# Reordering the prologue of a modulated self-attention kernel, and moving its last output through another buffer

**Profile.** The page is one execution under the profiler, slowest core; times in us unless marked ns, Lnnn a source line. Parts: engine busy times, 40 slices in busy tenths (PEclk is TensorE's granted clock), DMA queues, the critical chain, the costliest instruction groups (busy, mean ns, idle before and its releaser), DMA issues.

```text
span 135.8 us, 5477 instructions
## 1 busy us (share of the span) xinstructions
PE 110.9 (82%) x2328; PEld 80.0 (59%) x2328; DVE 81.1 (60%) x140; ACT 78.2 (58%) x123; POOL 78.8 (58%) x98
## 2 busy tenths in 40 slices
PE   0589995867499884969976997999969999998690
PEld 0554641333364744566565876888958898876560
DVE  5785577861899596439665246949834653354022
ACT  7913449668588494538952892996957558400000
POOL 8508206986197974249357708979949367394000
PEclk9999999999999997799997799999999999999868
DMA  4999645799865599549999996957999909738972
GB/s 116 351 400 420 241 117 133 183 249 231 170 147 123 127 202 331 130 104 276 266 207 286 293 175 170 310 150 185 284 327 292 319 29 247 243 105 174 396 281 81
DMA packets 25019, 30.11 MB, mean 222 GB/s; under 512 B 2736, under 2 KB 19888, under 8 KB 25008
## 3 DMA queue, kind: packets, MB, share of 16 engines
q1 hardware_dynamic: 20448, 24.07, 59.2%
q0 software_dynamic: 1536, 4.33, 14.1%
q10 hardware_dynamic: 3024, 1.57, 4.6%
HBM read 8.73 MB, written 7.86 MB: 122 GB/s over the span
## 4 chain that ended last, share of the span: by engine, by line
PE 46%; ACT 7%; issue 6%; ACTq 3%; DMA 2%; DVE 0%; DVEq 0%
PE proj L311 20%; PE banks L338 10%; PE score L322 8%; ACT k_side L648 3%; PE turned L328 3%; PE banks L328 3%; DMA xs<-mixed 2%; ACT a_stat L637 2%; ACTq L171 2%; PE proj L303 1%; ACT kT L613 1%; ACTq L181 1%; ACT attn L630 1%; DVE xT L499 0%; DVEq L49 0%
## 5 line engine op out<-in xcount | busy, mean ns | idle before, releaser
L311 PE MATMUL proj<-xs,wo 128*128 128x256 f32 x128 | 32.8, 407 | 4.0 <-issue 2.1
L303 PE MATMUL proj<-xs,wT 128*128 128x512 f32 x64 | 31.7, 633 | 3.6 <-ACT kT L613 3.2
L311 PEld LDWEIGHTS proj<-xs,wo 128*128 128x128 f32 x128 | 25.0, 203 | 8.4 <-issue 2.7
L546 POOL COPY k_turn<-k_flat 128x1024 f32<-128x1024 f32 x8 | 16.6, 2078 | 15.5 <-DMA k_flat<-kT 12.6
L322 PE MATMUL score<-k_quad,k_side 128*32 128x64 f32 x1024 | 18.4, 225 | 7.1 <-issue 4.6
L303 PEld LDWEIGHTS proj<-xs,wT 128*128 128x128 f32 x64 | 12.0, 203 | 16.0 <-issue 15.6
L338 PEld LDWEIGHTS banks<-v_quad,a_stat 128*32 128x32 f32 x1024 | 16.4, 111 | 8.5 <-ACT a_stat L637 7.8
L322 PEld LDWEIGHTS score<-k_quad,k_side 128*32 128x32 f32 x1024 | 16.2, 114 | 8.8 <-issue 6.2
L485 DVE RECIPROCAL inv_sum<-banks 128x32 f32<-128x32 f32 x16 | 5.7, 354 | 23.0 <-PE banks L338 23.0
L648 ACT ACTIVATE k_side<-k_turn,par 128x1024 f32<-128x1024 f32 x16 | 17.5, 1145 | 3.1 <-issue 3.1
L338 PE MATMUL banks<-v_quad,a_stat 128*32 128x68 f32 x1024 | 19.1, 227 | 0.1
(11 more groups left out here) (38 smaller groups left out, 93.5 us busy)
## 6 DMA issues: line engine op xcount, KB each, us to landing
xT<-x_in SPq DMA_DIRECT2D x8, 512.0 KB, 7.4
o_scratch<-mixed SPq DMA_DIRECT2D x7, 512.0 KB, 4.7
xs<-o_scratch SPq DMA_DIRECT2D x7, 512.0 KB, 6.2
y<-xT SPq DMA_DIRECT2D x7, 512.0 KB, 6.0
k_flat<-kT SPq DMA_DIRECT2D x48, 64.0 KB, 3.5
v_quad<-v_flat SPq DMA_DIRECT2D x16, 136.0 KB, 4.3
v_quad<-v_flat POOLq DMA_DIRECT2D x16, 136.0 KB, 3.7
k_quad<-k_turn SPq DMA_DIRECT2D x16, 128.0 KB, 4.6
```

What stands on the lines that cost most here:

```text
L303: last = pe.matmul(proj[c][:], wT[:, 0, i, c * P:(c + 1) * P], xs[:, n, i], start=(i == 0), stop=(i == CH - 1))
L311: last = pe.matmul(o_of_batch(proj[c][:], b), wo[:, n, b, i, c * P:(c + 1) * P], values.rearrange("p (s t) k -> p t s k", t=2), start=(i = ...
L546: pool.tensor_copy(k_turn[u % 2][:], k_flat[u % CBUF][:].rearrange("p h r -> p r h")).then_inc(k_turn_ready, 1)
```

**Timings so far.**

| | us |
|---|---|
| median of 3 runs | 139.53 (137.6 to 140.31) |
| profiled execution, its own time | 137.96 |
| its span in the profile | 135.8 |
| TensorE matmul busy | 110.9 (82%) |
| VectorE busy | 81.1 (60%) |
| ScalarE busy | 78.2 (58%) |
| GpSimd busy | 78.8 (58%) |
| one key side on ScalarE (L648, mean of 16) | 1.145 |

**Computes.**

```python
def modulated_linear(x, s, aff_w, aff_b, w, b):
    style = s @ aff_w.T + aff_b
    w_mod = w[None, :, :] * style[:, None, :]
    demod = rsqrt(sum(w_mod * w_mod, axis=2) + EPS)
    w_mod = w_mod * demod[:, :, None]
    return einsum('bni,boi->bno', x, w_mod) + b

kx = modulated_linear(x, s, k_aff_w, k_aff_b, k_w, k_b).reshape(B, N, H, D)
scores = einsum('bnhd,bnjd->bnhj', kx, kx) / sqrt(D)
A = softmax(scores, axis=-1)
out = einsum('bnhj,bnjd->bnhd', A, kx).reshape(B, N, F)
return x + modulated_linear(out, s, o_aff_w, o_aff_b, o_w, o_b)
```

**Change tried.** The masked key sides of units 0 and 1 are made on VectorE. For units 0 and 1 two of the eight key runs are issued by GpSimd, so that SyncE issues four. The output side's style sum and variance sum on TensorE come after the projections of units 1 and 2, the square root on ScalarE after the third unit's evacuation, and the demodulation of the output side on VectorE after `scale_x(3)`, ahead of `turn_v(0)`. The first x arrives as two DMAs and is scaled and projected half by half. `exponent(0)` comes ahead of ScalarE's key runs of unit 4. The last output goes into the key buffer `kT` of unit 7, once that unit's key runs have left it, instead of into `xs`.

```diff
@@ line 26 of before
 ACT_RUNS = 2
+POOL_RUNS = 2
+POOL_UNITS = 2
 OBUF = 2
@@ line 100 of before
-        oT = [o_rows(xs[:, n]) for n in range(OBUF)]
+        oT = [o_rows(xs[:, n]) for n in range(OBUF)] + [kT[:, LAST % KBUF]]
@@ line 138 of before
         k_projected = [sem(f"k_projected{c}") for c in range(CH)]
+        x_first_loaded, xs_first = sem("x_first_loaded"), sem("xs_first")
+        k_flat_pool = [sem(f"k_flat_pool{u}") for u in range(POOL_UNITS)]
         k_flat_loaded = [sem(f"k_flat_loaded{u}") for u in range(UNITS)]
@@ line 151 of before
         o_loaded = [sem(f"o_loaded{n}") for n in range(OBUF)]
+        last_o_loaded = sem("last_o_loaded")
         wo_ready = [sem(f"wo_ready{n}") for n in range(OBUF)]
@@ line 166 of before
             queue.wait_ge(mix_read, STEPS + 1)
-            wait_o_free(queue, LAST)
+            queue.wait_ge(k_flat_loaded[LAST], 16 * GROUPS)
             for v in groups:
-                queue.dma_start(oT[LAST % OBUF][:, v].rearrange("p c r -> p (c r)"),
-                                mixed[HEADS * v:HEADS * (v + 1), LAST % 2].rearrange("p d b e k -> p (d b e k)")).then_inc(o_loaded[LAST % OBUF], 16)
-
-        def move_k(queue, u, groups):
+                queue.dma_start(oT[OBUF][:, v].rearrange("p c r -> p (c r)"),
+                                mixed[HEADS * v:HEADS * (v + 1), LAST % 2].rearrange("p d b e k -> p (d b e k)")).then_inc(last_o_loaded, 16)
+        def sync_runs(u):
+            return range(GROUPS - ACT_RUNS - (POOL_RUNS if u < POOL_UNITS else 0))
+        POOL_PART, ACT_PART = range(GROUPS - ACT_RUNS - POOL_RUNS, GROUPS - ACT_RUNS), range(GROUPS - ACT_RUNS, GROUPS)
+        def wait_k_flat(engine, u):
+            if u < POOL_UNITS:
+                engine.wait_ge(k_flat_pool[u], 16 * POOL_RUNS)
+                engine.wait_ge(k_flat_loaded[u], 16 * (GROUPS - POOL_RUNS))
+            else:
+                engine.wait_ge(k_flat_loaded[u], 16 * GROUPS)
+        def move_k(queue, u, groups, loaded):
             for c in range(CH):
@@ line 179 of before
                 queue.dma_start(k_flat[u % CBUF][DIM * g:DIM * (g + 1)].rearrange("p h r -> p (h r)"),
-                                kT[:, u % KBUF, g].rearrange("p c r -> p (c r)")).then_inc(k_flat_loaded[u], 16)
+                                kT[:, u % KBUF, g].rearrange("p c r -> p (c r)")).then_inc(loaded[u], 16)
@@ line 216 of before
         def wait_o(engine, u):
-            engine.wait_ge(o_loaded[u % OBUF], 16 * (u // OBUF + (GROUPS if u == LAST else 1)))
+            if u < LAST:
+                engine.wait_ge(o_loaded[u % OBUF], 16 * (u // OBUF + 1))
+            else:
+                engine.wait_ge(last_o_loaded, 16 * GROUPS)
@@ line 249 of before
             load_w(0)
-            load_x(0)
+            sp.dma_start(xT[:, 0, 0], x[0, :, 0]).then_inc(x_first_loaded, 16)
+            sp.dma_start(xT[:, 0, 1], x[0, :, 1]).then_inc(x_loaded[0], 16)
             sp.dma_start(par[:, head:], params[:, head:]).then_inc(ident_loaded, 16)
                 load_x(u)
-            move_k(sp, 0, range(GROUPS - ACT_RUNS))
+            move_k(sp, 0, sync_runs(0), k_flat_loaded)
             for u in range(1, UNITS - LATE):
-                move_k(sp, u, range(GROUPS - ACT_RUNS))
+                move_k(sp, u, sync_runs(u), k_flat_loaded)
                 if u - 1 < NBUF:
@@ line 271 of before
                 if u < LATE:
-                    move_k(sp, UNITS - LATE + u, range(GROUPS - ACT_RUNS))
+                    move_k(sp, UNITS - LATE + u, sync_runs(UNITS - LATE + u), k_flat_loaded)
                 if u > 3:
@@ line 298 of before
-            def project(n, c):
+            def project(n, c, first=False):
                 for i in range(CH):
+                    if first and i == 1:
+                        pe.wait_ge(xs_ready, 1)
                     last = pe.matmul(proj[c][:], wT[:, 0, i, c * P:(c + 1) * P], xs[:, n, i],
-            def finish(n, c):
+            def finish(n, c, tile):
                 for b in range(BPU):
                     for i in range(CH):
-                        values = oT[n][:, :, i, RUN // BPU * b:RUN // BPU * (b + 1)]
+                        values = tile[:, :, i, RUN // BPU * b:RUN // BPU * (b + 1)]
                         last = pe.matmul(o_of_batch(proj[c][:], b), wo[:, n, b, i, c * P:(c + 1) * P],
@@ line 349 of before
                 for c in range(CH):
-                    pe.wait_ge(xs_ready, u + 1)
+                    if u == 0 and c == 0:
+                        pe.wait_ge(xs_first, 1)
+                    else:
+                        pe.wait_ge(xs_ready, u + 1)
                     if u > 0:
                         pe.wait_ge(proj_read[c], u)
-                    project(u % 2, c)
-                    if u == 0 and c == 0:
-                        pe.wait_ge(ident_loaded, 16)
-                        sum_style(1)
-                    if u == 0 and c == 1:
-                        sum_var(1)
+                    project(u % 2, c, first=(u == 0 and c == 0))
+                if u == 1:
+                    pe.wait_ge(ident_loaded, 16)
+                    sum_style(1)
+                if u == 2:
+                    sum_var(1)
             pe.wait_ge(k_side_ready, 1)
@@ line 403 of before
                             pe.wait_ge(wo_ready[1 - n], finished[n])
-                        finish(1 - n, beta)
+                        finish(1 - n, beta, oT[1 - n])
@@ line 416 of before
                     pe.wait_ge(proj_read[c], UNITS + u)
-                    finish(u % 2, c)
+                    finish(u % 2, c, oT[u % OBUF if u < LAST else OBUF])
@@ line 446 of before
+            def scale_half(u, i):
+                for b in range(BPU):
+                    tokens = xT[:, u, i].rearrange("p (v b k q) -> p b q v k", v=GROUPS, b=BPU, q=QUADS)[:, b]
+                    keys = xs[:, u % 2, i].rearrange("p (q b v k) -> p b q v k", v=GROUPS, b=BPU, q=QUADS)[:, b]
+                    last = dve.tensor_scalar(keys, tokens,
+                                             style[:, 0, i, BPU * u + b:BPU * u + b + 1], None, ALU.mult)
+                return last
             def scale_x(u):
                         dve.wait_ge(k_projected[c], u - 1)
-                for i in range(CH):
-                    for b in range(BPU):
-                        tokens = xT[:, u, i].rearrange("p (v b k q) -> p b q v k", v=GROUPS, b=BPU, q=QUADS)[:, b]
-                        keys = xs[:, u % 2, i].rearrange("p (q b v k) -> p b q v k", v=GROUPS, b=BPU, q=QUADS)[:, b]
-                        last = dve.tensor_scalar(keys, tokens,
-                                                 style[:, 0, i, BPU * u + b:BPU * u + b + 1], None, ALU.mult)
-                last.then_inc(xs_ready, 1)
+                scale_half(u, 0)
+                scale_half(u, 1).then_inc(xs_ready, 1)
+            def spread_side(u):
+                dve.wait_ge(k_turn_ready, u + 1)
+                for b in range(2):
+                    last = dve.tensor_scalar(k_side[u][:, :, b], k_turn[u][:], side_mask[:, b:b + 1], None, ALU.mult)
+                last.then_inc(k_side_ready, 1)
             def turn_v(u):
-                dve.wait_ge(k_flat_loaded[u], 16 * GROUPS)
+                wait_k_flat(dve, u)
                 if u > 1:
@@ line 507 of before
             square_w(0)
-            scale_x(0)
+            dve.wait_ge(x_first_loaded, 16)
+            scale_half(0, 0).then_inc(xs_first, 1)
+            dve.wait_ge(x_loaded[0], 16)
+            scale_half(0, 1).then_inc(xs_ready, 1)
             demodulation(0)
             scale_x(1)
-            styles(1)
             square_w(1)
             scale_x(2)
+            styles(1)
+            scale_x(3)
             demodulation(1)
-            scale_x(3)
             turn_v(0)
             scale_x(4)
+            spread_side(0)
             turn_v(1)
             scale_x(5)
+            spread_side(1)
             center(0)
@@ line 539 of before
             def turn_k(u):
-                pool.wait_ge(k_flat_loaded[u], 16 * GROUPS)
+                wait_k_flat(pool, u)
                 if u > 1:
@@ line 553 of before
                 pool.wait_ge(proj_read[c], UNITS + u + 1)
-                pool.wait_ge(x_loaded[u], 16)
                 pool.tensor_tensor(xT[:, u, c], xT[:, u, c], y_part[:, c], ALU.add).then_inc(y_added[c], 1)
@@ line 569 of before
                 pool.memset(k_quad[1][:, q], 0.0).then_inc(k_quad_zeroed[1], 1)
+            for u in range(POOL_UNITS):
+                move_k(pool, u, POOL_PART, k_flat_pool)
             for u in range(NBUF):
@@ line 606 of before
                 if u >= KBUF:
-                    act.wait_ge(k_flat_loaded[u - KBUF], 16 * GROUPS)
+                    wait_k_flat(act, u - KBUF)
                 k_groups = kT[:, u % KBUF, :, c].rearrange("p (q b) r -> p b q r", b=BPU)
@@ line 642 of before
                 act.wait_ge(k_turn_ready, u + 1)
+                act.wait_ge(k_side_ready, u)
```

(22 more changed lines are left out.)

**After the run.** The kernel now needs 2.1% more time.

| | before | changed |
|---|---|---|
| median, us | 138.88 (136.09 to 140.96, 10 runs) | 141.78 (139.19 to 142.87, 10 runs) |
| profiled execution, us | 137.96 | 142.73 |
| its span, us | 135.8 | 140.7 |
| TensorE busy, us | 110.9 | 112.8 |
| VectorE busy, us | 81.1 | 92.8 |

The changed kernel is slower: ratio 1.0206, 95% interval 1.0124 to 1.0289. Whether it is slower by more than 2% is not settled, as 1.02 lies inside the interval. Executions of one kernel spread by several us here, in a faster and a slower state; the ratio compares the faster ones, and both traces of the changed kernel (the second is in the last experiment) are of slower ones.

What follows compares the result with a forecast made beforehand. TensorE was taken to bound the loop, with VectorE's order and SyncE's queue deciding its first steps. 139.5 - 3.0 (end) + 1.6 (prologue) = 138.1 us, between 135.0 and 141.3.

Steps and rivals of the forecast that it cites:

- 3.0 us won at the end: Final projections: last output's DMA starts about 2.5 us earlier, 1.92 us wait goes, last projection about 1.7 us shorter.
- 1.6 us lost in the prologue: Before the loop fills: late values, late unit 2 keys and VectorE's key sides, partly offset by ScalarE and SyncE.
- the output side's demodulation would end at 25 us: Prologue: it waits for late variance sum and square root; unit 0's values then start 3.5 us later.
- unit 2's key runs would start near 29 us: SyncE's queue: they sit behind the load of unit 0's values, starting near 29 instead of 26.91 us.
- the scores of unit 2 at 52.90 us: TensorE: they came only after the 46.83 us `k_quad` load in SyncE's back-to-back queue.
- the contention that was feared with unit 6's load: End: some of the last output's gain may go to contention with unit 6's load; 3.0 us counted.
- VectorE's added work: Ahead of the first row maximum: four key sides, some 4.6 us at 1.145 us each, against 3.97 us idle.
- The prediction's rival: Prologue delays add some 5 us, the end returns only 1.92 us: about 142.6 us; slower by over 2% given 0.20.

Runs made afterwards that it cites:

- the last experiment: Kernel before with only the output side's style work late, 140.5 us; beside it the unedited changed kernel again, 142.01 us, and the kernel before, 140.18 us.

**Why the prediction was wrong.**

The forecast was 138.1 us, a small gain, as the sum of 3.0 us won at the end and 1.6 us lost in the prologue. Measured were 141.78 us against 138.88; the ratio of the two kernels is 1.0206 (1.0124 to 1.0289), a loss.

**The main cause.** One VectorE instruction, the last of the four that scale unit 5's x, lasted 7.2 us instead of 0.4, because GpSimd computed without a gap beside it (weight scaling, a key copy, weight scaling: 34.72 to 41.29). The softmax's first row maximum stood behind it in VectorE's program and came at 42.78 us instead of 33.27; TensorE idled 6.6 us behind it, had its 1.2 GHz level granted from 40 to 50 us (0.73 of full clock between 30 and 45 us, 1.00 before) and reached the final projections 8.6 us later. With GpSimd's weight scaling moved out of that stretch and no other edit, the four instructions took 1.45 us, the row maximum came at 38.03, the final projections 6.5 us earlier, and the kernel took 136.31 us (134.65 to 136.76). The 2.1 us by which the final projections were then still late are also what the late style work alone shows in its trace.

**What brought the two together.** Before, the scaling of unit 5 ran at 27.3 us: GpSimd's key copy beside it ended at 27.97, and behind the copy GpSimd only issued DMAs. The late demodulation of the output side moved unit 0's values from 21.36 to 24.85, the scaling of unit 4 was held by a key copy (3.49 instead of 1.50 us), and a key side took 1.4 us; so unit 5's scaling began at 33.3. With the style work back at its early place the kernel took 133.96 us (130.7 to 137.15), with the key sides back on ScalarE 136.7 us (135.49 to 140.51), with the late style work as the only change 140.5 us beside 140.18 for the kernel before. All of the prologue's changes without the late style work cost nothing that shows: 133.96 us against 134.34 for the kernel before with only the new last buffer, and final projections at 114.64 against 117.14 us. The late style work alone made the traced execution's span 3.3 us longer (139.1 against 135.8), which its times, with ranges of 5 us and more, neither confirm nor exclude. Together they cost some 7 us (141.78 against 133.96 and 134.34; they did not run beside each other, so this is a rough figure). The hold grew with what was added to the late style work: four scalings of 4.02 us with it alone, 5.99 with all but the key sides on VectorE, 8.24 with everything.

**The steps that held.** That the output side's demodulation would end at 25 us and unit 0's values start there (24.85). That unit 2's key runs would start near 29 us in SyncE's queue (28.04), though that queue set at most a small part of the loss: with the values still late and the weight scaling moved away the kernel took 136.31 us. The prediction also put the scores of unit 2 at 52.90 us behind that queue; their row names ScalarE's key side as what ended TensorE's wait of 2.46 us. That the end would gain: 3.0 us were counted for a hole that closes and a last projection at the full clock; the traces show 3.6 us with the whole change and 3.2 us with the buffer alone, and the contention that was feared with unit 6's load did not show.

**The step that failed.** The prologue's loss was put at 1.6 us, a figure with no working; up to the final projections the trace shows 8.6 us, and 6.5 of them went with GpSimd's weight scaling moved away. The forecast counted VectorE's added work as four key sides of 1.145 us, ScalarE's duration, against 3.97 us of idle time. The key sides were cheaper than that, 0.74 us each on VectorE. What the term left out was that instructions already there get longer where they land: 6.2 us more on unit 5's scaling (8.24 against 2.00) and 2.0 us more on unit 4's. The trace before the change already had the sign of it, unread: four scalings lasted 3.67 us at 36.53 beside GpSimd's key copy at 36.97, and 1.50 us at 23.26. The prediction's rival was told with a time of 142.6 us, near what came, but as a sum of late values, key sides and late keys with a gain of only 1.92 us at the end, and without the hold: that its figure was near is luck.

**Who waits for whom.** The long holds meet the same picture: a VectorE `tensor_scalar` from SBUF to SBUF waits while GpSimd computes on SBUF. The transposes (1.98 us beside a key copy on GpSimd at 21.36 before the change, 1.92 without one) and row maxima (0.68 us beside weight scaling in the run with key sides on ScalarE) do not. Not every such meeting is a hold of VectorE: with the weight scaling moved away, four scalings at 41.36 took 1.56 us, and the key copy that began beside their end, at 42.47, took 2.48 us, against 1.91 at 28.03 in the changed kernel. The Trainium skill, "SBUF — State Buffer", section "Who interferes with whom", states that VectorE in a 2-port mode and GpSimd share a port pair as an exclusive lock, that whoever issues first has it for the whole instruction while the other fully blocks, and names `tensor_scalar` as an op that can take it and `tensor_reduce` as one that cannot. These traces agree on which instructions wait, but not that the wait is for one instruction: 7.2 us for a 0.4 us instruction spanned nine of GpSimd's (four of weight scaling, a copy, four of weight scaling). The Trainium skill, "VectorE: DVE Perf Modes", section "Mode 2×_2P", states that fp32 `tensor_scalar` runs at two results a cycle there; the 0.74 us for the 1024 elements of a key side fit that, against 0.69 us for 512 elements of the `tensor_tensor` subtraction. That the scaling itself runs in this mode (0.44 us for 256 elements) no run here shows, so the shared pair as the reason of the hold is argued; that GpSimd's compute is what holds is shown.

**What stays open.** Why the hold ends after two of GpSimd's operations in the run with key sides on ScalarE (36.9 us) and after three in the changed kernel was not tried. A hold of unit 7's scaling inside the loop (5.53 us at 57.55 in the changed kernel, 1.89 us before the change, 5.11 us at 49.53 in the one with only the buffer changed) comes and goes between kernels; how much of the spread between executions it makes was not separated. With only the last output's buffer changed the medians lie 6.7 us apart on one chip (134.34 against 141.0), where the traces show 3.2 us at the end; the rest is not explained. The hold was not traced in the changed kernel's shorter executions (139.19 to 140.17 us).

**What to carry to other kernels.**

Before work is moved onto VectorE or later in its program, look at what GpSimd computes in the stretch where the following instructions will land: an SBUF-to-SBUF `tensor_scalar` beside a gapless run of GpSimd compute can last as long as that run (7.2 us for 0.4 us of work here). Compare the median with the maximum duration of a line before and after; a maximum far above the median is a wait that no idle time shows, and "VectorE busy" hides it (92.8 against 81.1 us). When a change has several parts, a gain at one end (3 us here) can be had without the part that loses: time each alone.

**What the runs showed of the hardware.**

- A VectorE `tensor_scalar` of 256 float32 elements a partition lasted 0.44 us as a median and 7.2 us beside nine back-to-back GpSimd instructions (34.72 to 41.29 us): the hold lasted over several GpSimd instructions, not only the one under way. With the late style work alone it ended in a gap of 0.36 us between GpSimd operations (group of 4.02 us, over at 36.39); with the key sides on ScalarE it ended without a gap, 0.27 us into a weight scaling (36.89).
- The held instruction began while GpSimd was issuing DMAs, with compute right behind (near 34.3 us in the changed kernel, near 31.9 with the key sides on ScalarE); where no compute followed the issue (weight scaling moved away, issue at 33.60), four scalings took 1.45 us.
- It was not always VectorE that took longer: with the weight scaling moved away, a key copy that began at 42.47 us, beside the end of four scalings begun at 41.36, took 2.48 us, the scalings 1.56.
- TensorE's granted clock was 0.50, its 1.2 GHz level, from 40 to 50 us in the changed kernel, around an idle time of 6.60 us, and from 128 to 131 us before the change, behind an idle time of 1.92 us; sixteen matmuls took 5.41 us there and 3.72 us at 1.00.
- A key side of 1024 elements took 0.74 us on VectorE and 1.145 us on ScalarE.
